# Attention of a MetaFormer block: order of the score and value products on TensorE

## The diff under test

In a step, the first pair of score products now waits for the first exponential of the step only (in the last step of a chunk still for both), then the value products of the step before are made, then TensorE waits for the second exponential and makes the second pair. The value products of the last step of a chunk move into the first step of the next; after the last chunk they stand alone. The leftovers stay at the end of their step.

```diff
                 def chunk(n, first=False):
                     for i in range(STEPS):
 
-                        pe.wait_ge(expd, n * HALVES + 2 * i + 2)
+                        at_seam = i == STEPS - 1
+                        pe.wait_ge(expd, n * HALVES + 2 * i + (2 if at_seam else 1))
                         scores(n, 2 * i + 3)
-                        if i == STEPS - 2:
-                            values(n, i, first)
-
-                            pe.wait_ge(expd, n * HALVES + 2 * i + 3)
-                            scores(n, 2 * i + 4)
-                        else:
-                            scores(n, 2 * i + 4)
-                            values(n, i, first)
+
+                        if i:
+                            values(n, i - 1, first)
+                        elif not first:
+                            values(n - 1, STEPS - 1, False)
+                        pe.wait_ge(expd, n * HALVES + 2 * i + (3 if i == STEPS - 2 else 2))
+                        scores(n, 2 * i + 4)
                         leftovers(n, i, first)
...
                 with pe.Fori(1, NW) as n:
                     chunk(n)
+                values(NW - 1, STEPS - 1, False)
                 total(NW - 1, 1)
```

## The program it belongs to

```python
q, k = _l2norm(q), _l2norm(k)                       # (1, 8, 4096, 32)
attn = jnp.einsum('bhsd,bhtd->bhst', q, k) * temperature[None]
attn = jax.nn.softmax(attn, axis=-1)                # 4096 x 4096 for each head
out = jnp.einsum('bhst,bhtd->bhsd', attn, v)
out = jnp.einsum('oc,bchw->bohw', w_proj, out)
x = x + out
```

## Baseline

| what | value |
|---|---|
| median of 3 runs | 2032.15 us (2031.64 to 2032.99) |
| profiled execution, its own time | 2030.63 us |
| span of its trace | 2028.8 us |
| PE, share of the span | 1787.3 us (88%) |
| DVE | 1566.7 us (77%) |
| ACT | 1255.6 us (62%) |
| exponentials, L567 | 1024, mean 1057 ns |
| VectorE's adds to the sums, L624 | 432, mean 2290 ns |
| score matmuls, L444 | 8216 in the trace, mean 384 ns |
| value matmuls, L453 | 4096, mean 596 ns |
| L621, first add of a half | 16, started from 204.2 to 1236.3 us |

### One profiled run, no edit

One profiled execution on the slowest core, in us unless ns is written; L12 is line 12 of the kernel. 1 busy time (PEld: TensorE's weight loads), 2 busy tenths in 40 slices (PEclk: granted clock), 3 DMA queues, 4 the chain that ended last, 5 costly groups with the idle time before them and its releaser, 6 DMA issues. The chain is left out here.

```text
span 2028.8 us, 47507 instructions
## 1 busy us (share of the span) xinstructions
PE 1787.3 (88%) x17921; PEld 874.8 (43%) x17922; DVE 1566.7 (77%) x1629; ACT 1255.6 (62%) x1604; POOL 191.9 (9%) x203
## 2 busy tenths in 40 slices
PE   6985999999999999999999999871579999999963
PEld 3443233333333333333333333371457676666741
DVE  6665999999899999998998999976944455445544
ACT  2443899898997998988989989533522222222212
POOL 5001000000000000000000000000013322332221
PEclk8998999999999999999999999855589999999985
DMA  1222000000000000000000000091001111111135
GB/s 52 62 69 55 19 10 10 12 10 10 20 3 20 10 11 12 10 10 17 4 21 10 7 15 10 2 359 55 0 27 41 39 39 41 41 39 39 41 98 174
DMA packets 54851, 77.22 MB, mean 38 GB/s; under 512 B 9120, under 2 KB 39408, under 8 KB 54672
## 3 DMA queue, kind: packets, MB, share of 16 engines
q1 hardware_dynamic: 45120, 47.21, 7.8%
q0 software_dynamic: 9552, 27.54, 4.4%
HBM read 44.04 MB, written 17.69 MB: 30 GB/s over the span
## 5 line engine op out<-in xcount | busy, mean ns | idle before, releaser
L567 ACT ACTIVATE Pb<-ps 128x1024 f32<-128x1024 f32 x1024 | 961.5, 1057 | 118.7 <-PE ps L444 109.3
L624 DVE TENSOR_TENSOR sums<-sums,Pb 128x2048 f32<-128x2048 f32 x432 | 989.3, 2290 | 58.9 <-ACT Pb L567 45.0
L444 PE MATMUL ps<-Q,K 98*32 98x512 f16 x8216 | 542.1, 384 | 52.3 <-ACT Pb L567 34.6
L453 PE MATMUL ps<-Pb,V 128*32 128x512 f32 x4096 | 532.0, 596 | 0.0
L444 PEld LDWEIGHTS ps<-Q,K 98*32 98x32 f16 x8216 | 179.6, 96 | 543.0 <-ACT Pb L567 357.1
L1057 PE MATMUL ps<-WX,xt 128*128 x1704 | 272.1, 309 | 11.0 <-issue 9.1
L1112 ACT ACTIVATE hT<-ps 128x512 f16<-128x512 f32 (+1 forms) x142 | 61.9, 487 | 340.4 <-PE ps L1064 340.4
L1140 DVE TENSOR_TENSOR hT<-ps,hT 128x512 f16<-128x512 f32 (+1 forms) x142 | 72.6, 553 | 192.9 <-ACT hT L1112 192.9
L1057 PEld LDWEIGHTS ps<-WX,xt 128*128 128x128 f16 x1704 | 147.2, 97 | 131.9 <-issue 30.8
L453 PEld LDWEIGHTS ps<-Pb,V 128*32 128x32 f32 x4096 | 124.4, 111 | 105.7 <-issue 1.5
L1074 PE MATMUL ps<-W2X,hT 128*128 x1278 | 151.4, 273 | 1.2 <-ACT hT L1112 1.2
(11 more groups left out here) (210 smaller groups left out, 1294.2 us busy)
## 6 DMA issues: line engine op xcount, KB each, us to landing
WX<-in_w SPq DMA_DIRECT2D x16, 682.0 KB, 10.9
Y<-expert_out POOLq DMA_DIRECT2D x16, 512.0 KB, 5.5
K<-kl SPq DMA_DIRECT2D x96, 64.0 KB, 2.0
Q<-X SPq DMA_DIRECT2D x192, 32.0 KB, 1.8
W2X<-in_w SPq DMA_DIRECT2D x8, 640.0 KB
xin<-in_x SPq DMA_DIRECT2D x8, 512.0 KB, 3.4
xres<-in_x SPq DMA_DIRECT2D x8, 512.0 KB, 3.4
normed<-XH SPq DMA_DIRECT2D x4, 1024.0 KB, 14.8
```

The source lines that it names most:

```text
L444: m = pe.matmul(ps[r * D:(r + 1) * D, score_banks(h) + b], K8[0:KR, f * HALF + j, t * P + r * D:t * P + (r + 1) * D], Q8[0:KR, f, j, :], s ...
L453: m = pe.matmul(ps[j * D:(j + 1) * D, bank(f)], V[:, t, (f * HALF + j) * D:(f * HALF + j + 1) * D], Pb[:, i % NP, j], start=t == 0, stop=t ...
L567: s.activation(Pb[:, i % NP, 2 * a:2 * a + 2], ps[:, at:at + 2], ACT.Exp).then_inc(expd, 1)
L624: v.tensor_tensor(sums[:, f], sums[:, f], Pb[:, i % NP], ALU.add).then_inc(v_sum, 1)
```

## On the chip

Change in run time: -1.5%.

The changed kernel took 2001.52 us (1999.86 to 2005.03, 4 runs) beside 2032.57 us for the kernel before (2031.64 to 2033.20, 4 runs): a ratio of 0.985, 95% interval 0.983 to 0.986. That is 31.05 us less, where 25 were forecast. The profiled execution took 1999.86 us with a span of 1998.1 us.

What follows compares the result with a forecast made beforehand. Three engines were taken as nearly full: TensorE's 67 us bounds the projection half, VectorE the other. Seven projection halves at 3.3 us plus some 2 us elsewhere make 25 us saved: 2007 us, range 1995 to 2023.

Steps and rivals of the forecast that it cites:

- the early wait and the place of the values both count: In attention steps: scores start one exponential earlier and values leave each block of leftovers, so ScalarE starves less; no work moves.
- total, denominators and transposes would starve ScalarE no more: In the leftovers of a half: with the values out of their block, these should no longer leave ScalarE without scores.
- a piece of the projection would cost ScalarE 1.7 us in place of 2.7: In halves with the projection: each piece, no longer behind the values, should starve ScalarE about 1.7 us instead of 2.7.
- the half with the projection gives 3.3 us: Seven halves with the projection: 3.3 us expected from each, 4.5 us at most, against 71.66 us before.
- the other half is bound by VectorE and all the rest gives some 2 us: Halves without projection, about 66 us: VectorE-bound, nearly nothing to gain; some 2 us expected outside the seven projection halves.
- The estimate of VectorE's work in it, 65.4 us: VectorE's work in a half: 27 adds of 2.31 us and about 3 us, 65.4 in all.
- The average of 68.8 us: Length of attention halves: 16 halves said to average 68.8 us, given beside about 66 us for the half without projection.
- The way to the other side: Late values free their ring-of-four buffer late, leftovers queue behind VectorE: 1.83 us stall in 15 halves, 2060 us; slower: 0.08.
- VectorE caps the gain: In the attention halves: VectorE's work of 65.4 us limits what can be saved, with nearly nothing left without projection.

## Looking back

### Why the prediction was nearly right

The kernel fell from 2032.57 to 2001.52 us. The main cause is that TensorE hands ScalarE its pairs of scores sooner, since the first pair waits for one exponential less and the value products no longer lie in one block with TensorE's other work: ScalarE's idle time ahead of its exponentials fell from 118.7 to 83.1 us, nearly all of it time without scores, with the same work on every engine. (The attention runs in chunks of 64 steps; a chunk is two halves of 32 steps, and only in the first of them TensorE also makes two pieces of the projection. In every half it makes some leftovers of the half before: the total of the sums, the denominators and the transposes.)

- *That the early wait and the place of the values both count, through ScalarE's supply of scores.* Right, and shown. With the early wait alone the kernel took 2017.6 us. With the new order of the values but without the early wait it took 2091.9 us, and with values one step behind at their old place 2045.0. The parts do not add up. Values between the pairs push the second pair back, and the runs show that this pays only where the first pair was begun one exponential sooner. Then values one step behind, between the pairs, take 16 us more off; without the early wait they add 60. Not all of the 16 us are a better supply of scores: with the early wait alone TensorE stood for some 3.5 us at three of six turns of the loop over chunks, and its granted clock fell behind four. In the changed kernel there was no such stall and one such fall. Halves behind undisturbed turns differ by 0.7 us and the others by 0.3, which over seven of each gives some 7 us; the rest goes with the turns.
- *That total, denominators and transposes would starve ScalarE no more.* Half right: in the chunk looked at the waits of 0.56, 0.80 and 0.40 us became none, 0.40 and 0.27, and 0.27. Of 1.76 us 0.94 stayed.
- *That a piece of the projection would cost ScalarE 1.7 us in place of 2.7.* Mis-sized: it cost 2.33 and 2.01. The pairs of scores on both sides of the first piece start 3.35 us apart, the piece and one pair, and ScalarE had only one exponential of 1.02 us to fill that time, which leaves the 2.33. It had no scores in hand: the transposes come one step ahead of the piece, and it had stood for 0.27 us just before.
- *That the half with the projection gives 3.3 us.* It gave 22.9 us in seven, 3.3 each, but in part by luck, since its parts missed in both directions. In the chunk looked at the two projection pieces gave 1.0 us, where 2.0 were expected, and the leftovers 0.8 in place of 1.8. The steps in which TensorE adds the sums, to which the forecast gave no figure, made up for it with 1.4: four steps went from 8.00 to 7.76 us.
- *That the other half is bound by VectorE and all the rest gives some 2 us.* This is the term of the sum that was mis-sized: it gave 7.9 us (6.8 in seven halves, 1.1 in the first half of all). The half went from 66.08 to 65.08 us. The estimate of VectorE's work in it, 65.4 us, was 0.3 too long, and the gaps that VectorE still had before were not counted as gain. This makes the 6 us between the forecast of 25 and the measured 31. The average of 68.8 us, called that of 16 halves, is that of the 15 distances between their starts; nothing hangs on it.
- *The way to the other side: values one step late hold their buffers, and cost a step per half, 27 us in all.* The price of lateness is real: 13 us when the values came a step later at their old place. But it came mainly through ScalarE's copies of the finished products, which waited for them in ScalarE's order. With these copies moved one step later the kernel took 2035.1 us, near the 2032.6 of before. In the changed kernel the late values are made earlier, between the pairs, and its copy of the sums that TensorE makes shows no wait. The buffers did cost a little: ScalarE's waits for VectorE's adds rose from 1.9 us before to 7.4 in the changed kernel.
- *That VectorE caps the gain.* Only in part. With half of VectorE's adds left out the changed kernel fell by 6 us, to 1995.5, although 460 us of VectorE work were gone; without TensorE's stalls at the turns of the loop it would be some 12, an estimate. TensorE's and ScalarE's own chain is nearly as long in every half.

The forecast had nothing on the turn of the loop over chunks. There ScalarE stands for some 2 us in both kernels, 11.9 us in six turns before and 11.1 after. In the turn looked at before, its next scores were done by 746.5 us and it took them up at 748.79.

Left open: what holds ScalarE at the turn of the loop, why TensorE sometimes stands there for some 3.5 us, and what decides whether the granted clock falls behind it.

### What to carry to other kernels

When one engine feeds another through a few buffers, look at how long the feeder is away between two hand-overs, not at its busy share. Wait for exactly the buffer that the next piece overwrites, and only then put other work between the pieces: the same reordering took 16 us off with the finer wait, about half of it together with fewer disturbances at the turns of the loop, and added 60 without it. When two orders of work differ by some us, compare stretches without such disturbances as well as the whole time. Before work is moved one step later, look for the in-order reader of its result.

### What the runs showed of the hardware

At each of the six turns of the loop over chunks ScalarE stood for 1.95 to 2.03 us before and 1.71 to 2.00 in the changed kernel, and TensorE behind it for 1.9 to 2.5. In three of the other kernels TensorE stood for 3.3 to 3.8 us at such a turn without a wait that the profile shows: at three of six turns with the early wait alone, at five where the values of the same step stood between the pairs, at four with half of VectorE's adds. How fast a kernel is does not tell whether it meets this stall: the changed kernel, the fastest that leaves nothing out, has none, and neither has the slowest.

Behind some turns TensorE ran several microseconds at a lower granted clock (0.70 and 0.63 over 5 us behind a stall of 3.56 us where the values of the same step stood between the pairs, 0.85 and 0.58 with half of VectorE's adds). The two levels are 2.4 GHz at 1.00 and 1.2 GHz at half of it, so such a stretch is a mixture of both. The clock fell behind two of six turns before (0.50 from 614 to 617 us) and one in the changed kernel (0.50 from 472 to 474 us), behind four with the early wait alone, with the values of the same step between the pairs and with half of the adds, behind three with both pairs waiting for both exponentials, and behind five in both kernels with late values at their old place. It is not bound to the stall: in the first two kernels it fell after TensorE had stood for 2.0 to 2.5 us, and behind a stall of 3.30 us, where the values of the same step stood between the pairs, it stayed at 1.00. In the kernel before a half with such a fall took 72.5 us and one without 71.6, in the changed kernel 69.6 and 68.1. The Trainium skill ("TensorE: Matmul & The Clock Gate", What's actually happening) says that the array's clock depends on how busy TensorE has been and that its idle state is 1.2 GHz; the falls behind a gap agree with that, and around that stall of 3.56 us the granted clock is 1.00 ahead of it and again some 6 us behind its end. What decides whether the stall or the fall comes was not tested.
